# A chunked scan laid over the partitions by four sequences, with its u and w made a tile ahead

## The diff under test

- The partitions of a tile now hold something else. The eight sequences are b = 4*i + g. Partition g*32 + r holds token r of a chunk of sequence group g, and the free dimension runs over the eight pairs e = 2*q + i of chunk q and half i ("slabs"). So in step q the four sequences g of a half sit on the four groups of 32 partitions (`lanes`), and VectorE's subtraction works on 128 partitions and 256 elements in place of 32 partitions and twice 512.
- `d["tok"]`, `d["m"]` and `d["t"]` are laid out for this. The projection stage stores tokens with 12 DMAs a sequence and M with 4. The loads of vb, kb and kn become contiguous per partition; kT is loaded in four DMAs by chunk.
- Attention is computed per step, in the upper halves of the PSUM banks whose lower halves hold the state sums. ScalarE copies it out (`copy_at`) and writes zeros in its place (`clear_at`), and POOL masks it, two instructions a step. ScalarE also copies q*S out of PSUM (`copy_rd`) and VectorE adds it at the end (`add_out`).
- Outputs lie on the wrong partitions for the gate stage and are moved by 16 DMAs a tile from SBUF to SBUF (`move_out`, on SP's queue).
- u and w of tile t+1 are made in halves inside the steps of tile t, in double buffers. Three turns of the balancing run before the first step; then one turn goes with each step, and one between tiles.
- The router's products join the beta products in the projection stage (12 columns in place of 4), and a scaled copy of the logits is kept in `st["cost"]`.
- kn is loaded on POOL's queue.

```diff
@@ project1
-                    sp.dma_start(d["tok"][i, b, :, :, :].rearrange("t p c -> p t c"), src[:, :, :]).then_inc(tok_stored[z], 16)
+                    for c in range(NB):
+                        cc = slice(c * CH, (c + 1) * CH)
+                        sp.dma_start(d["tok"][i, :, b % NB, :, c, b // NB, :].rearrange("t s e -> s t e"), src[cc, :, :])\
+                            .then_inc(tok_stored[z], 16)
...
-                for h in range(HL):
-                    for c in range(NB):
-                        cc = slice(c * CH, (c + 1) * CH)
-                        sp.dma_start(d["m"][b, h, :, c, :, :].rearrange("t i j -> i t j"), m[z][cc, h, :, cc])\
-                            .then_inc(m_stored[z], 16)
+                for c in range(NB):
+                    cc = slice(c * CH, (c + 1) * CH)
+                    sp.dma_start(d["m"][b % NB, c, b // NB, :, :, :, :].rearrange("h t i j -> i (h t) j"),
+                                 m[z][cc, :, :, cc].rearrange("i h t j -> i (h t) j")).then_inc(m_stored[z], 16)
...
-                last = nc.tensor.matmul(beta_ps[:, n * HL:(n + 1) * HL], st["hsT"][:, tile(n)],
-                                        w[:, 3 * P:3 * P + HL], start=True, stop=True)
+                last = nc.tensor.matmul(beta_ps[:, n * per_tile:(n + 1) * per_tile], st["hsT"][:, tile(n)],
+                                        w[:, 3 * P:3 * P + per_tile], start=True, stop=True)
@@ scan, SP
+            def load_uw(t):
+                after(sp, w_done, 2 * t)
+                for i, dst in ((2, vb), (1, kb)):
+                    sp.dma_start(dst[:, :, :], d["tok"][i, t, :, :, :, :, :].rearrange("g s q i c -> (g s) (q i) c"))\
+                        .then_inc(uw_in, 16)
+                sp.wait_ge(zero, 1)
+                for g in range(NB):
+                    sp.dma_start(inv[lanes[g], :, lanes[g]], d["t"][g, :, :, :, t, :, :].rearrange("q i h m j -> m (q i h) j"))\
+                        .then_inc(uw_in, 16)
+            def move_out(t):
+                sp.wait_ge(added, 2 * t + 2)
+                for g in range(NB):
+                    for q in range(NB):
+                        sp.dma_start(delta[lanes[q], :, g, t, :], outs[t % 2][lanes[g], 2 * q:2 * q + 2, :]).then_inc(moved, 16)
...
             for t in range(NB):
+                if t + 1 < NB:
+                    load_uw(t + 1)
+                    load_qk(t + 1)
+                move_out(t)
+            sp.wait_ge(moved, 16 * NB * NB * NB)
@@ scan, POOL
+            for n in range(NB * NB):
+                gp.wait_ge(at_raw, n + 1)
+                if n % NB == NB - 1 and n // NB < NB - 1:
+                    load_kn(n // NB + 1)
+                for e in (n % NB * 2, n % NB * 2 + 1):
+                    nc.gpsimd.tensor_tensor(at[:, :, e, :], at[:, :, e, :], bc(mask[:, :], HL), ALU.mult).then_inc(at_ready, 1)
@@ scan, PE: the products of a step, and its order
+            def project(t, q):
+                after(pe, state_ready, t * NB + q)
...
+                for i in range(2):
+                    for g, gg in enumerate(lanes):
+                        last = nc.tensor.matmul(ws_ps[gg, i * P:(i + 1) * P], wT[t % 2][:, 2 * q + i, gg],
+                                                state_[:, four * i + g, :], start=True, stop=True)
+                last.then_inc(ws_done, 1)
...
+                for q in range(1, NB):
+                    i = turn(t, q)
+                    if i < SINKHORN:
+                        turn_max(i)
+                    if q == 1 and t:
+                        turn_back(t - 1, 1)
+                    elif q == 2 and more:
+                        turn_u(t + 1, 1)
+                    elif q == 3 and more:
+                        weights(t + 1, 1)
+                    if i < SINKHORN:
+                        spread_max(i)
+                    project(t, q)
+                    if i < SINKHORN:
+                        sum_columns(i)
+                    read(t, q)
+                    attend(t, q)
+                    if more or q + 1 < NB:
+                        update(t, q)
+                    if more:
+                        (turn_u, weights, values)[q - 1](t + 1, 0)
+                if more:
+                    i = turn(t, NB)
                     turn_max(i)
+                    values(t + 1, 1)
                     spread_max(i)
+                    project(t + 1, 0)
                     sum_columns(i)
+                    by_head(t, 0)
@@ scan, VectorE
+            def adjust(t, q):
...
+                nc.vector.tensor_tensor(pair(ua), pair(u[t % 2]), ws_ps[:, 0:2 * P].rearrange("p (i c) -> p i c", i=2),
+                                        ALU.subtract).then_inc(ua_ready, 1)
+            def advance(t, q):
+                v.wait_ge(ds_done, t * NB + q + 1)
+                nc.vector.tensor_tensor(state_[:, :, :].rearrange("p (i g) c -> p g i c", i=2),
+                                        DS[:, :, 0:2 * P].rearrange("p g (i c) -> p g i c", i=2),
+                                        bc(bc(hmask[:, :], 2), four), ALU.mult).then_inc(state_ready, 1)
@@ scan, ScalarE: the order of a step
+                for q in range(1, NB):
+                    i = turn(t, q)
+                    if i < SINKHORN:
+                        row_exps(i)
+                    if q == 2 and more:
+                        copy_uT(t + 1, 1)
+                    elif q == 3 and more:
+                        copy_w(t + 1, 1)
+                    if i < SINKHORN:
+                        column_exps(i)
+                    copy_at(t, q - 1)
+                    clear_at(t, q - 1)
+                    copy_rd(t, q)
+                    logs(i)
+                    if more:
+                        (copy_uT, copy_w, copy_u)[q - 1](t + 1, 0)
```

More of the change, by code:

```diff
@@ L2006, in _ @@
         def _(sp):
[L2007 to L2013, removed]
@@ new lines, in read @@
+            def read(t, q):
+                if q == 0:
+                    pe.wait_ge(qk_in, (t + 1) * (5 * 16))
+                    pe.wait_ge(u_ready, 2 * t + 2)
+                after(pe, rd_ready, t * NB + q)
+                for i in range(2):
+                    for g, gg in enumerate(lanes):
+                        last = nc.tensor.matmul(rd_ps[gg, i * P:(i + 1) * P], qT[:, four * i + g, lanes[q]],
+                                                state_[:, four * i + g, :], start=True, stop=True)
+                last.then_inc(rd_done, 1)
@@ new lines, in attend, with update @@
+            def attend(t, q):
+                after(pe, at_clear, t * NB + q)
+                for i in range(2):
+                    some = slice(four * i, four * i + four)
+                    for h, hh in enumerate(lanes):
+                        last = nc.tensor.matmul(at_ps[:, h, i * P:(i + 1) * P], kT[hh, q, some, :], qT[hh, some, lanes[q]],
+                                                start=False, stop=False, skip_group_check=True)
+                last.then_inc(at_done, 1)
+            def update(t, q):
+                pe.wait_ge(ua_ready, t * NB + q + 1)
+                if q == 0:
+                    pe.wait_ge(kn_in, 16 * (t + 1))
+                for i in range(2):
+                    for g, gg in enumerate(lanes):
+                        last = nc.tensor.matmul(DS[:, g, i * P:(i + 1) * P], kn[gg, 2 * q + i, :], ua[gg, 2 * q + i, :],
+                                                start=False, stop=False, skip_group_check=True)
+                last.then_inc(ds_done, 1)
@@ new lines, in _ @@
+            turn_max(0)
+            spread_max(0)
+            sum_columns(0)
+            pe.wait_ge(zero, 2)
+            for g in range(NB):
+                clear(DS[:, g, :])
+            turn_max(1)
+            turn_u(0, 0)
+            turn_u(0, 1)
+            spread_max(1)
+            weights(0, 0)
+            sum_columns(1)
+            weights(0, 1)
+            turn_max(2)
+            project(0, 0)
+            values(0, 0)
+            values(0, 1)
+            spread_max(2)
+            read(0, 0)
@@ new lines, in _ @@
+            attend(0, 0)
+            sum_columns(2)
+            update(0, 0)
+            for t in range(NB):
+                more = t + 1 < NB
+                if t:
+                    turn_max(turn(t, 0))
+                    by_head(t - 1, 1)
+                    spread_max(turn(t, 0))
+                    read(t, 0)
+                    sum_columns(turn(t, 0))
+                    attend(t, 0)
+                    update(t, 0)
+                    turn_back(t - 1, 0)
+                for q in range(1, NB):
[21 more added lines that the diff above has]
+                    i = turn(t, NB)
```

473 lines of the change are left out of this document (252 added, 221 removed).

## What the kernel has to compute

```
q, k, v = silu(short_conv(h @ W.T)); beta = max(sigmoid(h @ b_w.T), 1e-6)
# per sequence and head, chunks of 32 tokens
T = inverse(I + strict_lower(kb @ k.T));  u = T @ (v*beta);  w = T @ kb
for each chunk:                 # S is the 32 x 32 state of a head
    attn  = lower(q_i @ k_i.T)
    u_adj = u_i - w_i @ S
    out_i = q_i @ S + attn @ u_adj
    S     = S + k_i.T @ u_adj
# the router: 20 rounds of Sinkhorn on -(h @ gate_W.T) / 0.05, rows and columns in turn
# then the top 2 of 8 experts per token
```

## The kernel as it stood

| what | us |
|---|---|
| median of three runs | 2892.59 |
| span of the profiled execution | 2899.3 |
| projection stage, first DMA to the next stage's | 1753.9 to 1926.5 |
| filter and solve | 1926.5 to 2064.8 |
| scan | 2064.8 to 2388.3 |
| gate stage from | 2388.3 |

### Its profile

One profiled execution on the slowest core, in us unless ns is written; L12 is line 12 of the kernel. 1 busy time (PEld: TensorE's weight loads), 2 busy tenths in 40 slices (PEclk: granted clock), 3 DMA queues, 4 the chain that ended last, 5 costly groups with the idle time before them and its releaser, 6 DMA issues. The chain is left out here.

```text
span 2899.3 us, 44712 instructions
## 1 busy us (share of the span) xinstructions
PE 2226.2 (77%) x15735; PEld 1457.5 (50%) x15735; DVE 1824.2 (63%) x3632; ACT 1169.3 (40%) x2599; POOL 998.6 (34%) x1222
## 2 busy tenths in 40 slices
PE   5488887999999999986738326769877756759990
PEld 2244443455555555553437224438766643438880
DVE  8788876667666766664626345969366658943333
ACT  3365655556555655563203233520111115533330
POOL 4512110555555555551753670000000006753330
PEclk8699998899999999996569656865566667869995
DMA  3312121844124400000139441333522002224543
GB/s 117 98 23 45 27 41 55 205 150 164 61 89 150 138 30 1 1 1 10 51 110 284 118 102 45 102 113 108 130 45 44 23 6 50 53 71 168 182 157 92
DMA packets 216752, 251.09 MB, mean 87 GB/s; under 512 B 63062, under 2 KB 197370, under 8 KB 215194
## 3 DMA queue, kind: packets, MB, share of 16 engines
q1 hardware_dynamic: 182426, 201.68, 24.1%
q0 software_dynamic: 14432, 32.21, 3.8%
q10 hardware_dynamic: 19680, 14.42, 1.6%
HBM read 193.03 MB, written 125.41 MB: 110 GB/s over the span
## 5 line engine op out<-in xcount | busy, mean ns | idle before, releaser
L1005 ACT ACTIVATE a_p<-a_s_ps,a_nmax 128x512 f32<-128x512 f32 (+3 forms) x512 | 267.2, 547 | 99.1 <-DVE a_nmax L919 99.1
L919 DVE TENSOR_REDUCE a_nmax<-a_s_ps 128x2 f32<-128x1024 f32 (+3 forms) x256 | 204.8, 821 | 139.2 <-PE a_s_ps L820 134.2
L977 POOL TENSOR_SCALAR a_p<-a_p,a_rden 128x512 f32<-128x512 f32 (+3 forms) x512 | 263.8, 535 | 13.2 <-DVE a_rden L926 13.1
L597 DVE TENSOR_REDUCE a_shift<-a_s_ps 128x2 f32<-128x1024 f32 (+3 forms) x256 | 202.2, 819 | 55.6 <-PE a_s_ps L504 53.3
L1016 ACT COPY a_e<-a_pt_ps 128x1024 f32<-128x1024 f32 (+3 forms) x256 | 174.8, 714 | 111.2 <-PE a_pt_ps L833 111.2
L833 PEld LDWEIGHTS a_pt_ps<-ident,a_p 128*128 128x128 f32 x1280 | 147.4, 141 | 127.2 <-issue 67.9
L662 ACT ACTIVATE a_e<-a_s_ps 128x1024 f32<-128x1024 f32 (+1 forms) x192 | 166.0, 884 | 110.6 <-PE a_s_ps L504 110.5
L815 PE MATMUL a_s_ps<-a_kT,a_qT 64*128 64x512 f32 (+3 forms) x1024 | 191.7, 470 | 7.2 <-ACT a_p L1005 2.4
L833 PE MATMUL a_pt_ps<-ident,a_p 128*128 128x128 f32 x1280 | 173.8, 275 | 17.5 <-ACT a_e L1016 17.5
L2847 DVE TENSOR_TENSOR f_act<-f_silu,f_gu 128x256 f32<-128x256 f32 x156 | 65.7, 421 | 167.1 <-ACT f_silu L2826 166.9
L847 PE MATMUL a_y_ps<-a_e,a_v 128*64 128x512 f32 (+3 forms) x1024 | 154.3, 444 | 9.7 <-DVE acc L938 4.7
(11 more groups left out here) (479 smaller groups left out, 5352.9 us busy)
## 6 DMA issues: line engine op xcount, KB each, us to landing
f_w<-in_wgud SPq DMA_DIRECT2D x39, 768.0 KB, 4.4
l_band<-in_fir_long SPq DMA_DIRECT2D x16, 768.0 KB, 4.6
x_w<-in_w POOLq DMA_DIRECT2D x78, 128.5 KB, 3.8
x_xr<-x_d SPq DMA_DIRECT2D x78, 128.0 KB, 3.8
y_d<-x_yr ACTq DMA_DIRECT2D x78, 128.0 KB, 3.8
parts_d<-p_parts SPq DMA_DIRECT2D x16, 384.0 KB, 2.5
a_qs<-parts_d SPq DMA_DIRECT2D x96, 64.0 KB
a_ks<-parts_d SPq DMA_DIRECT2D x96, 64.0 KB
```

Source lines behind the costliest of these rows:

```text
L597: last = nc.vector.tensor_reduce(shift[n % 2][:, i, :], bank_of("q", g)[:, :, c:c + (i + 1) * P], AX.X, ALU.max, negate=True)
L919: last = nc.vector.tensor_reduce(nmax[g % 4][:, 2 * at:2 * at + 2], s_ps[g % 2][:, :, c:c + width(i)], AX.X, ALU.max, negate=True)
L977: last = nc.gpsimd.tensor_scalar(piece, piece, rden[g % 4][:, 2 * at + h:2 * at + h + 1], 1.0, ALU.mult, ALU.mult)
L1005: last = nc.scalar.activation(p[g % 4][:, h, c:c + width(i)], s_ps[g % 2][:, h, c:c + width(i)], ACT.Exp, bias=nmax[g % 4][:, col], accum_ ...
```

## Expected

Bound: a chain across engines in the scan, no engine full, with the router's balancing as a floor. Scan 30 + 42.6 + 62.2 + 62.2 + 19.4 + 34 = 250.4 for 323.5 us (-73), projection -4: 2816 us, range 2783 to 2850.

## On the chip

Change in run time: -1.5%.

| | before | after |
|---|---|---|
| median, us | 2892.23 (2889.91 to 2893.2) | 2850.24 (2845.3 to 2850.5) |
| span of the profiled execution | 2899.3 | 2848.4 |
| projection stage begins at | 1753.9 | 1750.5 |
| projection stage | 172.7 | 167.5 |
| filter and solve | 138.3 | 137.1 |

The time after is 0.9848 of the time before, 95% interval 0.9834 to 0.9861: 42 us less. Forecast were 2816 us, 77 less; the measured median lies at the upper end of the forecast range of 2783 to 2850. Of the profiled spans 50.9 us went: 3.4 ahead of the projection stage, where nothing was changed, 5.2 in the projection stage, where 4 were forecast, 1.1 in the filter stage, and 43.1 in the scan, where 73 were forecast; 1.9 came back later. The filter stage's 1.1 is not the change's: the kernel before with the router's products alone moved, which has the old layout, spent 136.7 us there.

A forecast was written before the change was run, and what follows sets the result against it.

The forecast's parts named there:

- Start: Scan's start to the loop's first step: 30 us with three turns done; before, steps began at 35 with one.
- Steps: Scan steps: PE's tail and ScalarE's copy set the period; q=1 10.3, q=2 11.8, q=3 9.9, fourth turn 10.6 or 11.1 us.
- rival D: PE at the lower clock in every scan step, plus 5 us in start and end: 2830 us; chance 0.55 including the forecast.
- Moves out: 16 output DMAs a tile on SP delay the u and w loads: q=1 becomes 20.5 us in tiles 1 and 2 alone.
- The bound of 40 us more: Upper bound of the moves' stall in the scan, from the 3.00 us issue seen for a fifth big load: 16 x 2.5.
- Rival A: Scan's loads of u and w are not late, so twice 10.2 us go: 2796 us; chance 0.17.
- B: SP becomes the bound, slower than before: gain gone at 2.1 us a move, 2904 us at 2.3; chance 0.04.
- End: Scan from turn 19's start: 34 us, outputs added at 24.1, then 16 moves; choice of experts runs beside it.
- Projection: Projection stage: four larger m stores in place of 16 at its end, -4 us, bounds -6 and 0.
- The port (C): POOL's masks hold VectorE off the shared SBUF port in 16 masked scan steps: +27 us, 2843; chance 0.19.

## Afterwards

### Why the prediction was off

The direction and the place held, and so did the mechanisms but for one. The sum of the scan was short by 30 us: 4.3 in tile 0, 8.0 and 7.7 in tiles 1 and 2, 11.1 at the end, less 0.9 and 0.1 elsewhere. By terms these are 11.4 us in the steps, 8.6 in the stall, both mis-sized, and 11.1 at the end, where two waits in program order were overlooked.

1. **Start**: 29.1 for 30. Right, and the router's products free, as the run of them alone shows.

2. **Steps**: right in what sets the period (PE's tail, the copy, the row exponential behind it), which the exponential moved ahead (-17 us) confirms. Mis-sized by 3.4 to 4.3 us a tile. q=2 was to be 11.8 and took 12.9 to 13.1: the difference is as long as the table's load of 1.28 us, which stands behind the copy of w now, without a gap on either side. The step had been costed from the wait for logarithms, which holds one of the two table loads; the other was hidden before. q=1 took 11.6 to 11.9 once not stalled, for 10.3, mostly with PE at its lower rate: 11.0 had been worked out for that, and rival D stood on it. q=3 took 10.3 to 10.8 for 9.9; it takes 10.8 without masks too, so this is not the port.

3. **Moves out**: the stall came where it was said and for the reason said, and was 14.5 us in place of 10.2. From the start of q=1, the moves began at 3.6 us (forecast 3.9), the last load of inv was issued at 20.2 (15.1), and PE had it at 23.5 (18.2). The 5 us are sixteen moves at 0.65 us, 10.4 for 7.5, and the loads of inv, 4.96 for 2.3. The earlier trace rows has the two sizes that were used: of stores to DRAM, where these move from SBUF to SBUF, and of loads of inv that stood first in their group. The moves ahead are not what made these loads long, since tile 1's had none ahead of them and took as much:

```profile
2075.66 4.75 SPq L2036 DMA_DIRECT2D c_inv<-t_d  x4
```

What is new for both is that vb and kb are issued straight ahead of inv, where they came behind it before; tile 0's, issued 2.7 us after kb, took 2.26. No run exchanges them, so that this cause is not shown. The bound of 40 us more, from the 3.00 us issue, held both. Rival A (no stall) fell, and so did B: a move cost 0.65 us, and B needed 2.1.

4. **End**: 45.1 for 34. This step failed in kind. Its working followed the outputs to the moves and let the choice of experts "run beside it". It does not: ScalarE's program has the two copies of the outputs ahead of the last exponential, and VectorE's has the last adds behind the choice. Each chain waits for the other. The last add was done 32.3 us after the start of turn 19, for a forecast of 24.1. Exchanging the exponential and the copies brought it to 25.7 and took 6.8 us from this part (45.1 to 38.3); 16 moves at 0.18 us more than forecast are another 2.9. The 1.4 us that remain were not taken apart.

5. **Projection**: right. The stage took 5.2 us less, and 3.8 to 5.3 less in all kernels with its new stores, for 4. The four M stores took 1.93 us; 2.3 had been costed. The filter stage began 8.6 us sooner, but 3.4 of these the projection stage had already when it began. The stages after the scan gave 1.9 back: 512.9 us, and 511.1 to 515.0 in the other kernels with the change, for 511.0 before; why was not looked at.

**Rivals.** The port (C) is real, but it is on the path with 1.1 us, in the last step before turn 19, for which the forecast had charged 1. In q=1 to q=3 slack hides it, as was said. The masks themselves are worth more, 2.1 us in each fourth turn and 1.8 at the end, as a wait of the products by head that the forecast had in both places. In the fourth turn it had the masks done at 8.0 us and the turn at 11.1; they were done at 8.3, and the turn took 11.3. In tile 0, where the forecast had 10.6, the same wait made it 11.3 too. The lower clock (D) was the case in fact: 0.52 to 0.59 in windows as long as a tile from the first step on, 0.50 to 0.73 in single turns. Its forecast of 2830 still lacks the 8.6 us of the stalls and the 11 of the end, 2850 in all: that is the measured time, though partly by chance, since D's own 5 us for start and end overlap with the 11.

### What to carry to other kernels

When two chains share engines in written programs, cost a stretch by walking every engine's list past the first instruction that waits: the row exponential, the last exponential, the last adds and the loads each sat behind an instruction of the other chain, and moving three of them, with no change of work, gave more (47 us) than the rebuild itself (42). Price a DMA by one of its own kind and place in the queue, and where there is none, let the range say so. Loads whose buffers are free early go ahead of stores whose data is late. And a run that takes an engine's work away takes away its length and its use of a shared port together: which of the two held the others up has to be read from what each of them waited for.

### What the hardware showed that was not expected

- Less work on TensorE was partly paid back in clock: 56 us of products a tile at a granted 0.69 became 37 and 38 at 0.57 and 0.52, and issuing 512 of the scan's products twice raised the scan's granted clock from 0.57 to 0.67 with PE busy only 1 us longer.
- One DMA of 32 KB from SBUF to SBUF cost SyncE's queue 0.65 us to issue, sixteen in 10.42, and ScalarE's 0.68, eight in 5.43.
- VectorE's subtraction of 256 elements took 1.52 and 2.34 us beside GpSimd and 0.42 without, and each time it ended 0.3 us after GpSimd's second product: at 2116.6 after 2116.3, at 2198.5 after 2198.2. In the second case it was ready while the first of the two was running. The Trainium skill, SBUF — State Buffer, section "Who interferes with whom", calls the shared pair an exclusive lock and says, of VectorE's two-port modes, that whoever issues first gets it for the whole instruction; if that goes for this subtraction too, the wait would have ended with the first product, 1.25 us after 2195.7. Here it lasted through both. It is not so for every instruction: a cast of 128x128 elements began at 2302.35 in the same trace, beside the first of a pair of masks, and was done at 2303.33, 0.1 us after the second mask had begun.
